# A four-layer transformer block on one NeuronCore: attention laid between the expert pairs, PSUM dealt out anew

**Trace summary.** The page is one execution under the profiler, slowest core; times in us unless marked ns, Lnnn a source line. Parts: engine busy times, 40 slices in busy tenths (PEclk is TensorE's granted clock), DMA queues, the critical chain, the costliest instruction groups (busy, mean ns, idle before and its releaser), DMA issues.

```text
span 940.0 us, 18846 instructions
## 1 busy us (share of the span) xinstructions
PE 739.0 (79%) x6268; PEld 447.5 (48%) x6268; DVE 655.7 (70%) x1385; ACT 511.4 (54%) x936; POOL 418.5 (45%) x411
## 2 busy tenths in 40 slices
PE   5049898980696998997897898799789979986493
PEld 5037777770232336435543643553374355454371
DVE  3985788661665787688689688858968886773622
ACT  2736766651452554565565655646655656744442
POOL 5548776614451750472383166138315613522012
PEclk9999999996697897898899899879969978997567
DMA  8413543441000000000010010001001000000000
GB/s 304 147 51 89 169 132 78 72 58 42 21 1 0 27 9 2 18 17 2 12 34 3 2 36 9 0 11 33 0 0 33 11 0 11 13 1 12 2 1 23
DMA packets 32066, 34.89 MB, mean 37 GB/s; under 512 B 5152, under 2 KB 26144, under 8 KB 31232
## 3 DMA queue, kind: packets, MB, share of 16 engines
q1 hardware_dynamic: 27456, 24.71, 8.5%
q0 software_dynamic: 4544, 9.32, 4.8%
HBM read 24.70 MB, written 9.31 MB: 36 GB/s over the span
## 4 chain that ended last, share of the span: by engine, by line
PE 34%; issue 23%; DVE 22%; POOL 10%; ACT 6%; DMA 3%; ACTq 1%; SPq 0%; DVEq 0%; POOLq 0%; another core or an unknown queue 0%
PE ps L1556 6%; PE ps L1557 5%; PE ps L1558 5%; POOL b_al L632 4%; PE ps L1706 3%; PE ps_out L1556 2%; POOL stage L691 2%; POOL w L697 2%; DVE stage L1237 2%; DVE b_su L1376 2%; ACT a_r L815 2%; PE ps_out L1788 2%; PE ps_out L1557 2%; PE ps_out L1558 2%; ACT stage L834 2%
## 5 line engine op out<-in xcount | busy, mean ns | idle before, releaser
L632 POOL TENSOR_TENSOR b_al<-b_act,b_ah 128x512 f16<-128x512 f32 x136 | 159.3, 1172 | 201.8 <-ACT b_ah L861 186.9
L1376 DVE TENSOR_TENSOR b_su<-ps,b_silu 128x512 f32<-128x512 f32 x136 | 93.5, 688 | 57.3 <-PE ps L1706 28.4
L855 ACT ACTIVATE b_silu<-ps 128x512 f32<-128x512 f32 x136 | 80.0, 590 | 82.9 <-PE ps L1558 75.0
L861 ACT ACTIVATE b_ah<-b_act 128x512 f16<-128x512 f32 x136 | 85.0, 625 | 66.2 <-DVE b_act L1379 66.2
L668 POOL DMA_INDIRECT a_rows<-x_rows,slot_token x78 | 94.5, 1212 | 46.9 <-issue 18.2
L697 POOL TENSOR_TENSOR w<-w 128x512 f16<-128x512 f32 x32 | 36.8, 1154 | 175.8 <-ACT w L905 175.8
L1379 DVE TENSOR_TENSOR b_act<-ps,b_su 128x512 f32<-128x512 f32 x136 | 94.0, 692 | 5.5 <-POOL b_al L632 0.8
L691 POOL DMA_INDIRECT stage<-y_slots,idx_now x64 | 66.3, 1036 | 13.5 <-issue 9.8
L815 ACT ACTIVATE a_r<-ps,b1T 128x256 f32<-128x256 f32 x156 | 61.3, 476 | 19.4 <-PE ps L1558 15.2
L1788 PEld LDWEIGHTS ps_out<-cbuf,w 128*64 128x64 f32 x1024 | 65.4, 157 | 11.3 <-issue 6.8
L1788 PE MATMUL ps_out<-cbuf,w 128*64 128x18 f32 x1024 | 68.7, 226 | 0.0
(11 more groups left out here) (310 smaller groups left out, 1984.8 us busy)
## 6 DMA issues: line engine op xcount, KB each, us to landing
y_slots<-a_y SPq DMA_DIRECT2D x39, 128.0 KB
stage<-a_w SPq DMA_DIRECT2D x2, 1024.0 KB, 11.2
x_rows<-a_rows SPq DMA_DIRECT2D x8, 256.0 KB, 2.2
cxC_f<-ctxT SPq DMA_DIRECT2D x8, 256.0 KB, 2.9
out<-a_r SPq DMA_DIRECT2D x8, 256.0 KB, 2.2
a_rows<-x_rows,slot_token POOLq DMA_INDIRECT x78
a_r<-ctxT SPq DMA_DIRECT2D x1, 1024.0 KB, 6.2
cbuf<-ctxT SPq DMA_DIRECT2D x1, 1024.0 KB, 10.5
```

The lines of the kernel that those rows point to most:

```text
L632: pool.tensor_tensor(b_al[:, e % (LAG + 1), :], b_act[:, e % 2, :], b_ah[:, e % (LAG + 1), :], ALU.subtract).then_inc(b_al_ready, 1)
L855: act.activation(b_silu[:, e % 2, :], ps4[:, e % 2, :], ACT.Silu, scale=1.0 / WSCALE)\
L861: act.activation(b_ah[:, e % (LAG + 1), :], b_act[:, e % 2, :], ACT.Copy).then_inc(b_ah_ready, 1)
L1376: TT(b_su[:, e % 2, :], ps4[:, 2 + e % 2, :], b_silu[:, e % 2, :], ALU.mult).then_inc(b_u_used, 1)
```

**Timings so far.**

| what | value |
|---|---|
| median of three runs | 942.31 us (941.05 to 945.03) |
| the profiled execution | 942.14 us, span 940.0 us |
| mean granted clock of TensorE | 0.886 |
| busy: TensorE / VectorE / ScalarE / GpSimd | 739.0 / 655.7 / 511.4 / 418.5 us |
| share of the span | 79% / 70% / 54% / 45% |
| the chain that ended last | TensorE 34%, issue 23%, VectorE 22%, GpSimd 10%, ScalarE 6%, DMA 3% |

**Reference program.**

```python
# x: (64, 64, 128) tokens, ctx: (64, 64, 128); every layer adds tanh(gate) * f(layernorm(x))
x = x + tanh(g_xattn[0]) * moe_top2(layernorm(x), ctx)     # A: 8 experts, FFN 512, 2 chosen from ctx
x = x + tanh(g_ffn[0]) * moe_grouped(layernorm(x))         # B: 32 experts of 64, 8 chosen by groups, 1 shared
x = x + tanh(g_xattn[1]) * cross_attention(layernorm(x), ctx)   # C: 16 heads of 8, sequences of 64
x = x + tanh(g_ffn[1]) * ffn_ternary(layernorm(x))         # D: 128 -> 512 -> 128, exact GELU

# B, for all experts: combine is zero where an expert is not chosen
g = silu(einsum('th,eih->tei', h, w_gate)); u = einsum('th,eih->tei', h, w_up)
routed = einsum('tei,ehi->th', g * u * combine[:, :, None], w_down)
```

**Modification.** The iterations are written out for all engines, without a hardware loop. Every step gets a slot, the number of the pair beside which it is issued; a number from 17 on falls into the next iteration. PSUM is dealt out anew: gate and up rotate through three banks, the spread has one, scores and transposed probabilities and the hidden layer of D share two, the down sums have `ps_out` for themselves, and everything else takes `ps_misc` in turn. The down product has tokens on the partitions (the activations are the stationary operand, in four tiles of 128 tokens), so the copy `b_yT` and its transposes are gone. The normalised input of B and the routing weights have two buffers. The shared expert has no spread. `combine`, `ctx_lo`, `query_lo` and the low half of the key go from VectorE to GpSimd; the key masks are four instructions instead of eight; D's GELU is evaluated once and its high half copied.

```diff
-        SLOTS = dict(ctx=4, norm_C=1, T_C=6, q=8, k=10, norm_D=7, T_D=13, norm_B=16,
-                     weigh=13)
-
-        SLOTS_ALONE = dict(SLOTS, ctx=0, norm_C=0, T_C=4, q=6, k=0, norm_D=1, T_D=9)
-
-        def slots(i):
-            return SLOTS if has(i) else SLOTS_ALONE
-
-
-        LOOP = (3, NC - 1)
+        S = dict(probs_T=(13, 14, 17, 18), weighted=(14, 15, 18, 19), scores=(10, 11, 15, 16),
+                 exps=(12, 12, 17, 17), probs_copy=(13, 14, 18, 19), shift=(10, 11, 15, 16),
+                 heads_norm=(14, 15, 19, 20), o_T=21, o_hi=21, o_lo=22, project=22, c_update=23,
+                 ctx_hi=15, ctx_lo=16, k_pe=0, k_act=1, k_lo=2, masks=5, v_pe=3, v_dve=4,
+                 norm_C=4, rstd_C=4, normalise_C=5, T_C=6, C_hi=6, C_lo=7, q_pe=7, q_act=7, q_lo=8,
+                 norm_D=6, rstd_D=6, normalise_D=7, T_D=7, D_hi=8, D_lo=8, hidden=(8, 9), gelu=9, gelu_hi=10,
+                 gelu_lo=11, d_out=12, d_update=13,
+                 weigh=2, combine=4, norm_B=7, rstd_B=7, normalise_B=8, T_B=8, B_hi=9, B_lo=9, route=9, score=10,
+                 groups=10, mask=11, top=12, comb_T=13, comb_hi=13, comb_lo=14, gather=8, b_update=3)
 
...
 
...
+
+        GU, SPREAD, SC = ps4[:, 0:3, :], ps4[:, 3, :], ps2
+
+        def g_bank(n):
+
+            return GU[:, 2 * n % 3, :]
+
+        def u_bank(n):
+
+            return GU[:, (2 * n + 1) % 3, :]
+
+        def head_pair(n):
+
+            bank, half, pair = n // 4, n % 4 // 2, n % 2
+            return 2 * (2 * half + bank) + pair
 
...
+            def combine(c):
+
+                for k in range(TOP):
+                    pool.wait_ge(a_weighed, TOP * c + (k + 1))
+                    if k == 1:
+                        pool.wait_ge(a_half_added, c + 1)
+                    pool.tensor_tensor(xchunk(c), a_yg[:, k, :, :], xchunk(c), ALU.add)\
+                        .then_inc((a_half_added, a_x_done)[k], 1)
+
+            def ctx_lo(s, c):
+                pool.wait_ge(cx[s]["hi_ready"], c + 1)
+                at_least(pool, cx[s]["used"][0], cx[s]["used"][1] * c)
+                pool.tensor_tensor(cx[s]["lo"][:, :], cx[s]["f"][:, :], cx[s]["hi"][:, :], ALU.subtract)\
+                    .then_inc(cx[s]["lo_ready"], 1)
...
             def gelu(c, k):
                 act.wait_ge(d_h_ready, FC * c + k + 1)
                 at_least(act, d_gl_ready, FC * (c - 1) + k + 1)
+                act.activation(d_g[:, k, :], SC[:, k % 2, :], ACT.Gelu, bias=fb1_col[:, k:k + 1])\
+                   .then_inc(d_g_ready, 1)
+
+            def gelu_hi(c, half):
+                act.wait_ge(d_g_ready, FC * c + 2 * half + 2)
                 at_least(act, d_y_ready, c)
-                act.activation(d_g[:, k, :], ps4[:, k, :], ACT.Gelu, bias=fb1_col[:, k:k + 1])
-                act.activation(d_gh[:, k, :], ps4[:, k, :], ACT.Gelu, bias=fb1_col[:, k:k + 1])\
+                act.activation(d_gh[:, 2 * half:2 * half + 2, :], d_g[:, 2 * half:2 * half + 2, :], ACT.Copy)\
                    .then_inc(d_gh_ready, 1)
...
+                    in1=b_cT[0:E32, c % 2, :], op0=ALU.mult, op1=ALU.subtract).then_inc(b_cl_ready, 1)
 
             def pair(c, e):
 
                 n = NP * c + e
                 dve.wait_ge(b_silu_ready, n + 1)
-                dve.wait_ge(b_gu_ready, n + 1)
-                TT(b_su[:, e % 2, :], ps4[:, 2 + e % 2, :], b_silu[:, e % 2, :], ALU.mult).then_inc(b_u_used, 1)
-                dve.wait_ge(b_u_used, n + 1)
-                at_least(dve, b_al_ready, NP * c + max(e - 1, 0))
-                TT(b_act[:, e % 2, :], ps2[:, e % 2, :], b_su[:, e % 2, :], ALU.mult).then_inc(b_act_ready, 1)
+                dve.wait_ge(b_up_ready, n + 1)
+                if e < PAIRS:
+                    TT(b_su[:, n % 2, :], u_bank(n), b_silu[:, n % 2, :], ALU.mult).then_inc(b_u_used, 1)
+                    dve.wait_ge(b_u_used, n + 1)
+                    dve.wait_ge(b_spread_ready, PAIRS * c + e + 1)
+                    at_least(dve, b_al_ready, n - 1)
+                    TT(b_act[:, n % 2, :], SPREAD, b_su[:, n % 2, :], ALU.mult).then_inc(b_act_ready, 1)
+                else:
+                    at_least(dve, b_al_ready, n - 1)
+                    STT(out=b_act[:, n % 2, :], in0=u_bank(n), scalar=1.0 / WSCALE, in1=b_silu[:, n % 2, :],
+                        op0=ALU.mult, op1=ALU.mult).then_inc(b_act_ready, 1)
+                    dve.wait_ge(b_act_ready, n + 1)
+                    dve.engine_nop().then_inc(b_u_used, 1)
 
             def b_update(c):
-                dve.wait_ge(b_y_ready, c + 1)
-                STT(out=xchunk(c), in0=ps_misc[:, :].rearrange("p (j d) -> p j d", d=P),
+                dve.wait_ge(b_down_done, NP * (c + 1))
...
-            def query_lo(c):
-                dve.wait_ge(c_q_ready, c + 1)
+            def key_masks(c):
+
+                dve.wait_ge(c_k_ready, c + 1)
+                dve.wait_ge(c_kl_ready, c + 1)
                 at_least(dve, c_s_ready, BP * c)
-                TT(c_ql[:, :], c_q[:, :], c_qh[:, :], ALU.subtract).then_inc(c_ql_ready, 1)
-
-            def key_masks(c, step):
-
-                if step == 0:
-                    dve.wait_ge(c_k_ready, c + 1)
-                    at_least(dve, c_s_ready, BP * c)
-                    chain(TT(c_kl[:, :], c_k[:, :], c_kh[:, :], ALU.subtract))
-                    for r in range(2):
-                        chain(TS(c_km[:, 0, r, :], c_kh[:, :], headmask[:, r:r + 1], None, ALU.mult))
-                if step == 1:
-                    for r in range(2, 4):
-                        chain(TS(c_km[:, 0, r, :], c_kh[:, :], headmask[:, r:r + 1], None, ALU.mult))
-                    chain.sync()
-                if step == 2:
-                    for r in range(4):
-                        last = TS(c_km[:, 1, r, :], c_kl[:, :], headmask[:, r:r + 1], None, ALU.mult)
-                    last.then_inc(c_km_ready, 1)
+                for r in range(4):
+                    last = TS(c_km[:, :, r, :], c_khl[:, :, :], headmask[:, r:r + 1], None, ALU.mult)
+                last.then_inc(c_km_ready, 1)
...
             def gate_up(c, e):
-                x = (nB.hi[:, :], nB.lo[:, :])
+                n = NP * c + e
+                x = (nB.hi[:, c % 2, :], nB.lo[:, c % 2, :])
                 if e == 0:
-                    at_least(pe, c_shift_ready, BP * upto(c - 1))
-                    at_least(pe, d_gh_ready, FC * upto(c - 2))
-                at_least(pe, b_u_used, NP * c + max(e - 1, 0))
-                split_mm(ps4[:, e % 2, :], wpart(wgu_g, e), x).then_inc(b_g_ready, 1)
-                split_mm(ps4[:, 2 + e % 2, :], wpart(wgu_u, e), x)
+                    pe.wait_ge(nB.hi_ready, c + 1)
+                    pe.wait_ge(nB.lo_ready, c + 1)
+                at_least(pe, b_u_used, n - 1)
+                split_mm(g_bank(n), wpart(wgu_g, e), x).then_inc(b_g_ready, 1)
+                at_least(pe, b_silu_ready, n)
+                split_mm(u_bank(n), wpart(wgu_u, e), x).then_inc(b_up_ready, 1)
 
             def spread(c, e):
 
                 if e == 0:
                     pe.wait_ge(b_cl_ready, c + 1)
-                    at_least(pe, c_pT_copied, BP * upto(c - 1))
-                    at_least(pe, d_y_used, upto(c - 2))
-                at_least(pe, b_act_ready, NP * c + max(e - 1, 0))
-                if e < PAIRS:
-                    w = sel[:, e, :, :].rearrange("p a b -> p (a b)")
-                    last = pe.matmul(ps2[:, e % 2, :], w, b_cT[:, :], start=True, stop=True)
-                else:
-                    last = pe.matmul(ps2[:, e % 2, :], unscale16[:, :], ones16[0:1, :], start=True, stop=True)
-                last.then_inc(b_gu_ready, 1)
+                at_least(pe, b_act_ready, NP * c + e)
+                w = sel[:, e, :, :].rearrange("p a b -> p (a b)")
+                pe.matmul(SPREAD, w, b_cT[:, c % 2, :], start=True, stop=True).then_inc(b_spread_ready, 1)
 
             def down(c, e):
+                n = NP * c + e
                 if e == 0:
-                    at_least(pe, c_y_used, upto(c - 1))
-                    at_least(pe, b_yT_ready, upto(c))
-                pe.wait_ge(b_ah_ready, NP * c + e + 1)
-                pe.wait_ge(b_al_ready, NP * c + e + 1)
-                split_mm(ps_out[:, :], wpart(wdn, e), (b_ah[:, e % (LAG + 1), :], b_al[:, e % (LAG + 1), :]),
-                         start=(e == 0), stop=(e == NP - 1)).then_inc(b_down_done, 1)
-
-            def b_out_T(c):
-                misc_use(b_x_done, c + 1)
-                pe.wait_ge(b_yT_ready, c + 1)
+                    at_least(pe, b_x_done, c)
+                pe.wait_ge(b_ah_ready, n + 1)
+                pe.wait_ge(b_al_ready, n + 1)
                 for j in range(JT):
                     t = slice(j * P, (j + 1) * P)
-                    last = pe.transpose(ps_misc[:, t], b_yT[:, t], ident[:, :])
-                last.then_inc(b_y_ready, 1)
-
```

(155 more changed lines are left out.)

465 lines of the change are left out of this document (162 added, 303 removed).

**Effect.** The edit cost 21.6% of the run time.

The kernel after the change takes 1145.41 us (median of four runs, 1144.06 to 1149.98), the kernel before 943.53 us. The ratio is 1.2157, with a 95% interval from 1.2118 to 1.2195: slower by about 203 us. Some executions of a kernel run in a slower state, at a lower granted clock; the ratios here compare the other executions alone, the medians are of all.

What follows compares the result with a forecast made beforehand. TensorE's work, about 65 us an iteration at full clock, was taken as the bound, plus 2 for down sums and 7 of waits. 245 + 44 + 66 + 444 + 73 = 872 us, 8 times in 10 between 822 and 922.

Steps and rivals of the forecast that it cites:

- 74 us an iteration: Each of six full iterations: about 65 us of TensorE work, 2 for down sums, 7 of waits.
- 289 us up to the first update of layer B: Start of the kernel: 245 us of other work, then 44 us for the first iteration.
- 66 for the second chunk: The iteration without a third chunk was put at 66 us.
- The six full iterations: Main stretch of the kernel: six iterations of 74 us, 444 us in the sum.
- TensorE waits 7 us an iteration for other engines: Charge for TensorE's waits on ScalarE and VectorE, given one small bank, one spread bank and two for scores.
- The mixture keeps the clock at 1.00: Attention laid between expert pairs runs at full clock, not 0.75, so its matmuls shrink from 30.0 to 22.5 us.
- TensorE needs 65 us an iteration: TensorE's work in a full iteration: 42.7 us expert plus 22.5 us attention matmuls.
- VectorE falls from 64 to 57 us: VectorE's work per iteration shrinks from 64.3 to about 57 us; GpSimd takes steps up in idle time.
- The down product costs 2 us an iteration more: The down sums load four times as many weights, put at 2 us an iteration.
- About four more table changes an iteration: ScalarE changes tables about four times more in each iteration, at 1.28 us each.
- The rival that the prediction named: In-order queues stall at handovers and table loads delay SiLU: 86 us an iteration, 956 us; chance of slower 0.08.
- After the last pair 73 us instead of 105: End of the kernel: half of one chunk's attention leaves the 105 us, about 73 stay.

**Why the prediction was wrong.**

The main cause of the slowdown is the order of the steps inside a slot (the work issued beside one pair of experts), with nothing ready ahead. TensorE issued a pair's gate and up products behind the attention step of the slot before; that step waited for VectorE to free a bank; and VectorE's freeing step stood behind the pair products that waited for the previous gate and up products. So the two engines took turns. The number that shows it: with the gate and up products issued one slot earlier, and nothing else changed, the kernel went from 1145.4 to 1054.2 us, and VectorE's waiting for these products from 151.1 us in 440.6 to 26.9 in 395.6. With the scores at the slot's end it took 1020.8 us, and with four more steps in other slots 1005.2. By the ratios these three moves bring back 0.1499 of 0.2157, seven tenths of the loss, with the same banks and the same matmuls.

TensorE in one iteration of each kernel (mean of four, one profiled execution each, us):

| kernel | iteration | idle | busy | granted clock |
|---|---|---|---|---|
| before | 81.1 | 10.2 | 70.9 | 0.91 |
| after | 110.2 | 29.6 | 80.5 | 0.85 |
| after, gate and up products a slot ahead | 98.9 | 22.6 | 76.3 | 0.85 |
| the same, scores at the slot's end | 92.3 | 19.6 | 72.7 | 0.91 |
| the same, four more steps in other slots | 89.9 | 15.1 | 74.8 | 0.88 |
| after, products a slot ahead, but VectorE's pair products last in its slot | 107.5 | 25.9 | 81.7 | 0.80 |

The prediction gave TensorE 74 us an iteration, 67 of work and 7 of waits. The 36 us that are missing are 22.6 of idle time and 13.5 of work that took longer. Its other terms were 289 us up to the first update of layer B, 66 for the second chunk and 73 behind the last; measured are 310.3, 91.5 and 90.4. The six full iterations, 444 us in the sum and 650.1 measured, are the main part of the miss.

Point by point:

- *TensorE waits 7 us an iteration for other engines.* This is the step that failed. Measured are 29.6 us idle an iteration, and even the kernel before had 10.2. The prediction counted some sixteen users of one bank, one bank for the spread and two for scores, and charged 7 us for all of them, from no row. It did not follow one slot through both queues; done once, this shows a cycle of gate and up, products, freeing step and attention step in which neither engine has anything ready ahead, 6.6 us in a slot with a weighted sum of the attention.
- *The mixture keeps the clock at 1.00.* Wrong, and the second step that failed. The mean granted clock is 0.85 after and 0.91 before; a share of 30% of the time at half speed where it was 18% (both are twice the gap to 1). The lower clock now also falls on the expert work, which in the kernel before ran at 1.00 in a stretch of 46 us. It goes with the order: the same matmuls ran at a mean of 0.80, 0.85, 0.88 and 0.91 in different orders. Which waits or which small matmuls bring it down was not tested. The Trainium skill describes, in "TensorE: Matmul & The Clock Gate", section "HAM oscillation — how this bites in real kernels", a matmul kernel that waits in every step, there for DMA, and starts each step at the lower clock. The trace here agrees in part: the waits are for other engines, and in the kernel after the gate product at 510.33 us, behind a wait of 0.97 us and a weighted sum of 1.87 us, takes 0.43 us a matmul where the one before took 0.21.
- *TensorE needs 65 us an iteration.* It is busy 80.5. The lower clock has a large part in that (80.5 x 0.85 is 68, an estimate of the same work at full clock); the floor was never reached, so it says nothing of the pace.
- *VectorE falls from 64 to 57 us.* Measured 59.0, and GpSimd had room for the rest. Right, and worth nothing: VectorE had time left, and waited 37.8 us an iteration for the up product alone.
- *The down product costs 2 us an iteration more.* With the wide product put back in a reordered kernel the ratio was 1.088 (1.079 to 1.098), with the narrow one 1.084 (1.080 to 1.087). No cost is seen; 2 us in each of eight iterations would have brought it to about 1.066.
- *About four more table changes an iteration.* They are 43 instead of 22 in eight iterations, 2.6 more. With Copy and Identity in place of the exponential and the GELU, and so without any in the pipeline (54 us of loads), the kernel took 1129 and 1148 us, against 1144 to 1150; ScalarE had been waiting for TensorE anyway, so the loads mostly fell into idle time. The rival that the prediction named, in-order queues that stall at each handover with table loads that hold up the SiLU, had the mechanism of the handovers right and its table part wrong. Its 86 us an iteration were 24 too few and its price, 956 us, far too low; with only the six iterations changed its sum is 944.
- *After the last pair 73 us instead of 105.* By the last update of layer B 90.4 us are left. The direction was right, the gain half as large. Here the sum did not follow its words: half of an attention stretch of 37 us is 18.5, which would have left 86.7 us, near what was measured.

What remains open. After all reordering 0.0658, some 62 us, are left. An iteration of that kernel is 8.8 us longer than before, 4.9 of them idle time of TensorE and 3.9 busy time at the lower clock. Leaving out the table loads in that order took about 10 us, but with intervals that overlap and no less idle time of TensorE. TensorE's largest wait is then at the spread matmul, whose single bank must be read first, 3.56 us in one slot. Putting the attention behind the pairs again, with the new banks, took 1271.2 us, with 47 us for the attention alone where 37 sufficed before for more work. This speaks for the banks as holder of a part of the rest, but it is not shown: no run gave the spread or the scores their second bank back, since all eight banks are taken.

**What to carry to other kernels.**

Idle time of an engine in a profile is no room as such: before steps are laid into it, write down one slot of every engine's queue and follow who waits for whom; if a bank is freed by a step that queues behind work that itself waits for the same engine's next product, the engines will take turns. Issue the product that feeds the other engine first, before anything that may wait. And a buffer that lost its second copy can decide which order is the good one: here the same move (the pair's products last) brought 15 us in one order and cost 71 in the other.

**What the runs showed of the hardware.**

TensorE's clock can be at its lower level while it is fully busy. In the kernel with the gate and up products a slot ahead, the scores at the slot's end and four more steps moved, two stretches of 5.3 us (from and to, length, then busy time with the number of instructions in brackets for PE, PEld, DVE, ACT, POOL, then the granted clock, the DMA share and GB/s):

```profile
486.40:491.70 5.30, 1.74 (x13) 1.21 (x13) 5.20 (x17) 1.72 (x3) 0.96 (x2) 0.74 0.00 0
...
512.80:518.10 5.30, 5.23 (x39) 2.53 (x31) 3.95 (x4) 2.65 (x5) 4.36 (x5) 0.50 0.05 12
```

In the first it was busy 1.74 of 5.3 us, in the second 5.23 of 5.3, yet the clock of the second is 0.50; it had been 1.00 in the stretch before, in which TensorE was busy 3.62 of 5.2 us. That stretch held a wait of 1.58 us, which ended at 511.33, and the clock fell at about 512.8, within the matmuls of the scores. So busy time alone doesn't tell that work is done at full speed. Whether the wait or the small matmuls behind it brought the clock down was not tested. The clock also differs between executions of one kernel: with the products ahead and the scores at the slot's end, 1013.9 us at a mean clock of 0.890, 1018.2 at 0.883, 1023.5 at 0.877 and 1035.5 at 0.860.

The table loads take 1.28 us each, before and after. With 42 of them left out of the kernel after, 54 us in all, the faster of two executions gained some 16 us.
